# The last unit of a gated state-space scan: other places for the first batch's totals, the last squares and the row loads

## The chip, the cores and the metric

One Trainium2 chip, one core. The metric is the time on the device in microseconds, as the median of three runs; the kernel before took 2039.81 us (2033.04 to 2040.48).

## The reference

Two layers over x of 2 batches x 512 rows x 512 columns. The change lies in the second layer's mixer and in the sum at its end:

```python
proj = einsum('bsd,od->bso', rmsnorm(x), in_proj_w)      # gate, hidden/B/C, dt
hBC  = silu(causal_conv(hBC, conv_w, conv_b))            # 4 taps
# chunks of 128 rows, 128 heads of 64 in 8 groups, state 128
Y_diag = einsum('bcijh,bcjhp->bcihp', (C B^T) * L, hid * dt)
Y_off  = einsum('bclhn,bchpn,bhcl->bclhp', C, prev_states, exp(A_cs))
y  = Y_diag + Y_off + D_res
yg = y * silu(gate)
yg = yg * rsqrt(mean(yg * yg over the group's 1024 channels) + EPS)
s  = residual + einsum('bsd,od->bso', yg * gnorm_w, out_proj_w)
x  = x + s * g                                           # g = silu(feed-forward)
```

## The kernel before

The mixer runs over 16 units, one for each group of channels (8) and batch (2). A unit has eight slots, k = 0 to 7, one for each 128 of its 1024 channels, with 512 rows in four tiles. In a slot the kernel scans tile k, makes the states of k + 1, transposes k + 2, and multiplies the gated y of k - 1 with its slice of the output weights, each product in three passes of a high and a low part; meanwhile it projects and convolves the next unit. The outputs of a unit gather in four banks (`s_ps_o`), and the squares in `s_ssq`, which GpSimd adds slot by slot; a matmul with ones then sums them over the channels. The last unit (group 7, batch 1) has no next one to project. The first batch is complete once its own last unit's outputs are added in slot 0 of the last unit; in slots 2 to 5 GpSimd multiplies its four row tiles by g, and in slots 3 to 6 VectorE adds x (`dve_total`), with g and x loaded over weight buffers. Behind the last slot VectorE scales and adds the second batch's four tiles, and each is stored. A bank of PSUM is written again only after its reader has released it, and each engine follows one fixed order.

Of the kernel before, what the change touches and what calls it, by code (L numbers as in the profile page):

```python
# [9 lines left out]
ALU = mybir.AluOpType  # L10
ACT = mybir.ActivationFunctionType

P = 128
T = 1024
NT = T // P
D = 512
KD = D // P
NB = 2
SEQ = T // NB
TB = SEQ // P  # L20
# [15 lines left out]
KC = CG // P  # L36
# [1388 lines left out]
NLOAD = len(LOADS)  # L1425
# [29 lines left out]
def mixer(nc, a, acc, ident, ones, h_hi, h_lo, group_dram, acs_dram, x1_dram, g_dram, weights, out):  # L1455
# [13 lines left out]
    with ExitStack() as ctx:  # L1469
# [6 lines left out]
        par = sb("s_par", [P, 2, 66])  # L1476
# [124 lines left out]
        def bank(un, job):  # L1601
            return ps[:, bank_of(un, job), :]
# [35 lines left out]

        g_b = w_lo[:].rearrange("p b (h d) -> p (b h) d", d=D).bitcast(F32)

        def sp_back(sp, n):
            rows_of = slice(n * TB, (n + 1) * TB)
            if n == 0:
                sp.wait_ge(w_lo_ready, UNITS * NLOAD)
            if n == 0:
                sp.dma_start(x1_b, x1_dram[:, rows_of, :]).then_inc(back[n], 16)
            else:
                sp.dma_start(end_x1[:], x1_dram[:, TB:NT - 1, :]).then_inc(back[n], 16)
            if n == 0:
                sp.wait_ge(tile_ready, UNITS * NCONV)  # L1650
            else:
                for slot in weights.g_stored:
                    sp.wait_ge(slot, 16 * NT // 4)
            sp.dma_start(g_b if n == 0 else end_g[:], g_dram[:, rows_of, :]).then_inc(back[n], 16)

        def sp_back_last(sp):
            sp.wait_ge(out_ready, 1)
# [2 lines left out]
        def pool_product(pool, n, t):  # L1660

            pool.wait_ge(op_took, (UNITS - NB if n == 0 else UNITS - NB - 1) * TB + t + 1)
            pool.wait_ge(back[n], 32)
            nc.gpsimd.tensor_tensor(acc[:, n * TB + t, :], acc[:, n * TB + t, :],
                                    g_b[:, t, :] if n == 0 else end_g[:, t, :], ALU.mult).then_inc(product_ready, 1)

        def dve_total(dve, n, t):

            dve.wait_ge(product_ready, (t if n else TB + t) + 1)
            dve.wait_ge(back[n], 48 if n and t == TB - 1 else 32)  # L1670
            nc.vector.tensor_tensor(acc[:, n * TB + t, :], acc[:, n * TB + t, :],  # L1671
                                    x1_b[:, t, :] if n == 0 else end_x1[:, t % (TB - 1), :], ALU.add).then_inc(out_ready, 1)
# [36 lines left out]
        def sp_unit(sp, un):  # L1709
            v = un.ahead(1)  # L1710
            if not un.scans:
                sp.dma_start(mask[:], a["mask"]).then_inc(mask_loaded, 16)
            for k in range(KC):
                if not un.last:
                    if k == (2 if un.scans else 0):
                        sp_params(sp, v, None if un.first or not un.scans else un.u * KC)
                    for c in loads_of(k):
                        if un.scans or c >= 2:
                            sp_load(sp, v, c)
                elif k == 1:  # L1720
                    sp_back(sp, 0)
                if un.u == UNITS - NB - 1 and k == 1:
                    sp_back(sp, 1)
                if un.u == UNITS - NB and k == 5:
                    sp_back_last(sp)
                job = ("T", *divmod(k + 2, KC))
                if exists(un, job):
                    sp_rows(sp, un.ahead(job[1]), job[2], free=un.scans)
                if un.scans:
                    if not (un.first and k < 2):  # L1730

                        sp.wait_ge(wo_lo_ready, un.u * KC + k - 1)
                    sp.dma_start(wo_raw[:, k % 2, :], a["w_out"][bass.ds(un.g * KC + k, 1), :, :]
                                 .rearrange("o p n -> (o p) n")).then_inc(wo_loaded[k % 2], 16)

        def sp_last(sp):
            sp_out(sp, range(NT))
# [46 lines left out]
        def pe_op(pe, v, k, tiles, each=False):  # L1784
# [8 lines left out]
            if each or tiles[-1] == TB - 1:  # L1793
                mm.then_inc(op_done, 1)

        def pe_ssq(pe, v, dst):

            pe.wait_ge(ssq_ready, v.at(KC - 1, KC - 2))
            for t in range(TB):
                mm = nc.tensor.matmul(dst[:, 3 * P + t:3 * P + t + 1], ssq[:, t * P:(t + 1) * P], ones[:, 0:1], start=True, stop=True)  # L1800
            mm.then_inc(ssq_done, 1)

        def pe_diag(pe, v, k, dst):

# [54 lines left out]

        def pe_last(pe):  # L1860
            v = Unit(GROUPS - 1, 1)
            for t in range(TB):
                if t == 2:
                    pe.wait_ge(took["OFF"], v.at(KC, KC - 1))
                    pe_ssq(pe, v, bank(v, ("OFF", 0, KC - 1)))
                pe_op(pe, v, KC - 1, (t,), each=True)


# [62 lines left out]
        def act_y(act, un, k):  # L1931
            act.wait_ge(y_ready, un.at(KC, k))
            if not (un.first and k < 2):

                act.wait_ge(op_done, un.u * KC + k - 1)
            nc.scalar.activation(y_hi[:, k % 2, :], bank(un, ("DIAG", 0, k)), ACT.Copy,
                                 scale=par[:, un.b, 58 + k:59 + k]).then_inc(y_hi_ready, 1)

        def act_sq(act, un, k):

            if k >= 2:
                act.wait_ge(ssq_ready, un.u * (KC - 1) + max(k - 2, 1))
            elif not un.first:
                act.wait_ge(ssq_ready, un.u * (KC - 1))
            if un.last and k == KC - 1:
                act.wait_ge(y_lo_ready, un.at(KC, k))
            nc.scalar.activation(sq[:, k % 2, :], bank(un, ("DIAG", 0, k)), ACT.Square).then_inc(sq_ready, 1)  # L1947

        def act_wo(act, un, k):
            act.wait_ge(wo_loaded[k % 2], 16 * (un.u * (KC // 2) + k // 2 + 1))  # L1950
# [112 lines left out]
        def dve_skip(dve, v):  # L2063
            dve.wait_ge(par_loaded[v.b], 48 * (v.g + 1))
            nc.vector.tensor_scalar(skip4[:, v.b], par[:, v.b, 50:58], 4.0, None, ALU.mult).then_inc(skip_ready, 1)

        def dve_y_lo(dve, un, k):
            if un.last and k == KC - 1:
                dve.wait_ge(y_hi_ready, un.at(KC, k))
            else:  # L2070
                dve.wait_ge(sq_ready, un.at(KC, k))
            nc.vector.scalar_tensor_tensor(y_lo[:, k % 2, :], bank(un, ("DIAG", 0, k)), par[:, un.b, 58 + k:59 + k],  # L2072
                                           y_hi[:, k % 2, :].bitcast(F32), ALU.mult,
                                           ALU.subtract).then_inc(y_lo_ready, 1)

# [16 lines left out]
        def dve_out(dve, v):  # L2092
            dve_rrms(dve, v)
            for t in range(TB):
                dve_out_tile(dve, v, t)

        def dve_yoff(dve, un, k):

            dve.wait_ge(done["OFF"], un.at(KC, k))
            dve.wait_ge(scale_ready, un.at(HG, 2 * k + 1))  # L2100
            nc.vector.tensor_tensor(yoff[:], bank(un, ("OFF", 0, k))[:, 0:3 * P], scale[:, k % 2, :],  # L2101
                                    ALU.mult).then_inc(took["OFF"], 1)
# [9 lines left out]
        def dve_y_carried(dve, un, k):  # L2112
# [3 lines left out]
            dve.wait_ge(took["OFF"], un.at(KC, k))  # L2116
            nc.vector.tensor_tensor(y, y, yoff[:], ALU.add).then_inc(y_chain, 1)

        def dve_y_gated(dve, un, k):

            y = bank(un, ("DIAG", 0, k))
            dve.wait_ge(y_chain, (un.u * KC + k) * 2 + 2)
            nc.vector.tensor_tensor(y, y, gate[:, k, :], ALU.mult).then_inc(y_ready, 1)

        def dve_unit(dve, un):
            v = un.ahead(1)
# [2 lines left out]
            for k in range(KC):  # L2129
# [1 line left out]
                tile = channel_tile_before(un, k)  # L2131
                st = (un.ahead(st_job[1]), st_job[2], bank(un, st_job)) if exists(un, st_job) else None

                if un.scans:
                    dve_yoff(dve, un, k)
                if tile:
                    dve_conv(dve, *tile, 1)
# [23 lines left out]
                    dve_turn(dve, un.ahead(turn_job[1]), turn_job[2], bank(un, turn_job))  # L2161
                if k == 3 and not un.last:
                    dve_skip(dve, v)
                if k == 0 and un.scans and not un.first:
                    dve_out(dve, un.ahead(-1))
                if un.scans:
                    dve_y_lo(dve, un, k)
                if k == BC_SLOT and not un.last:
# [8 lines left out]
                    dve_silu(dve, v, B_AT, b_bank)  # L2177
                elif not un.last:
                    dve_gate(dve, v, k, bank(un, ("G", 1, k)))
                if un.u >= UNITS - NB and 3 <= k < 3 + TB:  # L2180
                    dve_total(dve, 1 - un.b, k - 3)

        def dve_last(dve):
            v = Unit(GROUPS - 1, 1)
# [44 lines left out]
        def pool_unit(pool, un):  # L2229
            v = un.ahead(1)  # L2230
            for k in range(KC):
                job = ("ST", *divmod(k + 1, KC))
                if not un.last:
                    for c in split_early(un, k):
                        pool_w(pool, v, c)
                if exists(un, job):
                    pool_m(pool, un.ahead(job[1]), job[2])
                if un.scans:
                    pool_wo(pool, un, k)
                    if k:  # L2240
                        pool_sum(pool, un, k)
                if not un.last:
                    for c in split_late(un, k):
                        pool_w(pool, v, c)
                if un.u >= UNITS - NB and 2 <= k < 2 + TB:
                    pool_product(pool, 1 - un.b, k - 2)

        def schedule(eng, unit, end):

# [137 lines left out]
```

## Time and profile before

| what | value |
|---|---|
| three runs | 2033.04, 2039.81, 2040.48 us |
| profiled execution | 2035.17 us, span 2032.8 us, mean granted TensorE clock 0.991 |
| busy: TensorE, VectorE, ScalarE, GpSimd | 1968.1, 1588.7, 1481.0, 1233.1 us |
| share of the chain that ended last | TensorE 75%, VectorE 2% |
| 1960 to 1975 us: TensorE, VectorE, ScalarE, GpSimd busy of 15 us | 9.90, 12.30, 10.26, 4.09 us |
| 1990 to 2005 us: the same | 11.36, 12.49, 12.74, 13.79 us |
| 2005 to 2015 us: TensorE busy, granted clock | 8.18 us of 10, 0.83 |
| 2024 to 2033 us: TensorE, VectorE busy of 9 us | 2.01, 5.47 us |
| GpSimd, mean of one: mask, split of the output weights, sum of squares | 1.297, 1.304, 1.296 us |

Times in the trace are counted from the start of the span. The last unit's scan begins at about 1959 us. In the timeline a row is an engine's instruction, or several alike in a row, with its start, its duration, its line in the kernel, its output and inputs; the bracket is the idle time before it and what ended it.

### The profile page before, as it was taken

What the parts mean: (1) busy time and instruction counts of PE and PEld (TensorE: products, weight loads), DVE (VectorE), ACT (ScalarE), POOL (GpSimd) and SP (SyncE); (2) the same over time, 40 slices, a digit from 0 to 9 for tenths busy, and PEclk for the clock granted to TensorE, in tenths of its full rate; (3) what the DMA queues carried; (4) which work ended last, traced back from release to release, by engine and by line L of the source; (5) the groups of instructions that cost most, each with busy time, mean ns of one, the idle gap of its engine ahead of it and who ended that gap; (6) DMA issues with size and microseconds to landing.
All of it is one profiled execution on the core that took longest, in us unless ns stands there. A gap on an engine that the chain in (4) does not pass through costs nothing.

```text
span 2032.8 us, 32833 instructions
## 1 busy us (share of the span) xinstructions
PE 1968.1 (97%) x10898; PEld 1582.2 (78%) x10898; DVE 1588.7 (78%) x2979; ACT 1481.0 (73%) x2970; POOL 1233.1 (61%) x852
## 2 busy tenths in 40 slices
PE   7998999898999999999999999999999999999987
PEld 6574666677888888888888888888888888888875
DVE  7757798756787877787788787878787878778877
ACT  5244766546787878787878787878787877878775
POOL 5643677543666665666666566565656566566756
PEclk9999999999999999999999999999999999999999
DMA  5615233443434343433333333333333334343432
GB/s 204 191 50 148 84 93 95 135 155 117 130 91 131 113 129 96 130 94 129 117 124 122 105 118 107 115 128 114 113 114 116 111 113 130 129 130 100 138 119 83
DMA packets 114472, 242.00 MB, mean 119 GB/s; under 512 B 23681, under 2 KB 24705, under 8 KB 113794
## 3 DMA queue, kind: packets, MB, share of 16 engines
q1 hardware_dynamic: 110466, 227.32, 35.4%
q0 software_dynamic: 3840, 12.59, 2.2%
q8 instruction: 89, 1.46, 0.3%
q14 instruction: 77, 0.63, 0.1%
HBM read 227.01 MB, written 12.85 MB: 118 GB/s over the span
## 4 chain that ended last, share of the span: by engine, by line
PE 75%; DVE 2%; issue 1%; ACT 0%; POOLq 0%; POOL 0%; DVEq 0%; ACTq 0%
PE s_ps L72 13%; PE s_ps L74 13%; PE s_ps L73 13%; PE s_ps L1810 6%; PE s_ps_o L74 6%; PE s_ps_o L72 6%; PE s_ps_o L73 6%; PE s_ps L1780 5%; PE s_ps L1818 4%; PE s_ps L1772 3%; PE s_ps L1800 1%; PE s_ps L1758 1%; DVE s_cv L2042 0%; PE s_ps L1764 0%; DVE xs L1671 0%
## 5 line engine op out<-in xcount | busy, mean ns | idle before, releaser
L2204 POOL TENSOR_TENSOR w_lo<-w_raw,w_hi 128x1024 fp32r<-128x1024 f32 x142 | 339.9, 2399 | 534.8 <-ACT w_hi L1873 534.8
L72 PE MATMUL s_ps<-h_hi,w_hi 128*128 128x512 f32 x1152 | 463.9, 403 | 5.2 <-DVE s_hid L2047 3.3
L74 PE MATMUL s_ps<-h_hi,w_lo 128*128 128x512 f32 x1152 | 451.2, 392 | 0.0
L73 PE MATMUL s_ps<-h_lo,w_hi 128*128 128x512 f32 x1152 | 449.7, 390 | 0.0
L2042 DVE SCALAR_TENSOR_TENSOR s_cv<-s_ps,s_par,s_cv 128x511 f32<-128x511 f32 (+2 forms) x480 | 355.6, 744 | 15.2 <-ACT s_cv L1916 9.4
L2221 POOL TENSOR_TENSOR s_lm<-s_lm,s_cbt 128x512 f32<-128x512 f32 x256 | 326.2, 1297 | 12.5 <-ACT s_lm L1898 12.5
L1891 ACT ACTIVATE s_lm<-s_rows,s_steps 128x128 f32<-128x128 f32 x1024 | 312.4, 390 | 0.4 <-PE s_ps L1810 0.4
L1916 ACT ACTIVATE s_cv<-s_ps,s_par 128x512 f32<-128x512 f32 x160 | 124.7, 779 | 222.9 <-PE s_ps L74 222.7
L72 PEld LDWEIGHTS s_ps<-h_hi,w_hi 128*128 128x128 f32 x1152 | 217.2, 189 | 51.6 <-DVE s_cT L2047 4.4
L74 PEld LDWEIGHTS s_ps<-h_hi,w_lo 128*128 128x128 f32 x1152 | 216.8, 188 | 47.7
L73 PEld LDWEIGHTS s_ps<-h_lo,w_hi 128*128 128x128 f32 x1152 | 217.6, 189 | 41.5
L2101 DVE TENSOR_TENSOR s_yoff<-s_ps,s_scale 128x384 f32<-128x384 f32 x128 | 71.3, 557 | 189.3 <-PE s_ps L1818 189.2
L72 PE MATMUL s_ps_o<-s_wo_hi,s_y_hi 128*128 128x512 f32 x512 | 212.7, 415 | 1.3 <-DVE s_y_lo L2072 1.3
L74 PE MATMUL s_ps_o<-s_wo_hi,s_y_lo 128*128 128x512 f32 x512 | 202.4, 395 | 0.0
L73 PE MATMUL s_ps_o<-s_wo_lo,s_y_hi 128*128 128x512 f32 x512 | 201.2, 393 | 0.0
L2226 POOL TENSOR_TENSOR s_wo_lo<-s_wo_raw,s_wo_hi 128x512 fp32r<-128x512 f32 x128 | 166.9, 1304 | 2.7 <-ACT s_wo_hi L1953 2.7
L2214 POOL TENSOR_TENSOR s_ssq<-s_ssq,s_sq 128x512 f32<-128x512 f32 x96 | 124.5, 1296 | 48.4 <-ACT s_sq L1947 48.4
L1873 ACT ACTIVATE w_hi<-w_raw 128x1024 fp32r<-128x1024 f32 x142 | 147.1, 1047 | 3.9 <-PE s_ps L74 3.9
L1898 ACT ACTIVATE s_lm<-s_lm 128x512 f32<-128x512 f32 x256 | 147.7, 625 | 2.9
L1810 PE MATMUL s_ps<-s_lm,s_hdt 128*64 128x128 f32 x2048 | 140.1, 279 | 0.0
L1906 ACT ACTIVATE s_scale<-s_rows 64x384 f32<-64x384 f32 x256 | 132.4, 517 | 3.2
L1922 ACT ACTIVATE s_ps<-s_cv 128x512 f32<-128x512 f32 x160 | 96.4, 602 | 46.0 <-DVE s_cv L2042 43.0
(283 smaller groups left out, 4113.8 us busy)
## 6 DMA issues: line engine op xcount, KB each, us to landing
w_raw<-in_w_in SPq DMA_DIRECT2D x144, 512.0 KB, 3.6
s_rows<-acs_dram SPq DMA_DIRECT2D x256, 256.0 KB, 4.4
s_wo_raw<-in_w_out SPq DMA_DIRECT2D x128, 256.0 KB, 3.4
w_raw<-in_gu_q SPq DMA_DIRECT2D x14, 512.0 KB, 3.6
f_d_q<-in_d_q SPq DMA_DIRECT2D x28, 256.0 KB, 2.7
f_d_w<-in_d_s SPq DMA_DIRECT2D x28, 256.0 KB, 3.5
table<-shifted SPq DMA_DIRECT2D x16, 256.0 KB, 2.6
xs<-in_x SPq DMA_DIRECT2D x8, 256.0 KB, 6.2
```

The lines of the kernel that those rows point to most:

```text
L72: nc.tensor.matmul(dst, l_hi, r_hi, start=start, stop=False)
L73: nc.tensor.matmul(dst, l_hi, r_lo, start=False, stop=False)
L74: return nc.tensor.matmul(dst, l_lo, r_hi, start=False, stop=stop)
L1810: mm = nc.tensor.matmul(dst[e * HP:(e + 1) * HP, c], hdt[:, k % 2, j, e * HP:(e + 1) * HP], lm[:, (2 * k + e) % 4, c], start=True, stop=True)
L1873: nc.scalar.activation(w_hi[:, slot, :], w_raw[:, slot, :], ACT.Copy).then_inc(w_hi_ready, 1)
L1891: ins = nc.scalar.activation(lm[:, h % 4, c], rows[:, h % 4, c], ACT.Relu, bias=steps[:, v.b, 2, i, h:h + 1], scale=-1.0)
L1898: nc.scalar.activation(lm[:, h % 4, :], lm[:, h % 4, :], ACT.Exp, scale=-1.0).then_inc(exp_ready, 1)
L1906: nc.scalar.activation(scale[e * HP:(e + 1) * HP, k % 2, :], rows[e * HP:(e + 1) * HP, h % 4, P:], ACT.Exp).then_inc(scale_ready, 1)
L2042: nc.vector.scalar_tensor_tensor(dst, src[:, 0:SEQ - d], par[:, v.b, 4 * j + 3 - d:4 * j + 4 - d], dst, ALU.mult, ALU.add).then_inc(conv_c ...
L2204: nc.gpsimd.tensor_tensor(w_lo[:, slot, :], w_raw[:, slot, :], w_hi[:, slot, :].bitcast(F32), ALU.subtract).then_inc(w_lo_ready, 1)
L2221: nc.gpsimd.tensor_tensor(lm[:, h % 4, :], lm[:, h % 4, :], cbt[:, v.b].rearrange("p c i -> p (c i)"), ALU.mult).then_inc(m_ready, 1)
L2226: nc.gpsimd.tensor_tensor(wo_lo[:, k % 2, :], wo_raw[:, k % 2, :], wo_hi[:, k % 2, :].bitcast(F32), ALU.subtract).then_inc(wo_lo_ready, 1)
```

## The change

The two loads for the first batch's end (`g_b`, `x1_b`) become two functions and are issued in slots 2 and 4 of the last unit, behind that slot's other loads, where both stood ahead of slot 1's. GpSimd's products move from slots 2 to 5 to slots 4 to 7. VectorE's totals move to slot 7: one ahead of y_off, one between the gating and y_lo, two behind y_lo. In slot 0 VectorE takes the y_off of slot 1 ahead of the previous unit's outputs. The gated y of the last slot is written to `s_tg` in SBUF rather than over its PSUM bank. GpSimd's last sum of squares goes: two rounds of four matmuls with ones, one over the sum to slot 6 ahead of the last output product, the other over the last slot's squares behind its first tile, add into one PSUM bank.

```diff
@@ -1638,20 +1638,20 @@
 
         g_b = w_lo[:].rearrange("p b (h d) -> p (b h) d", d=D).bitcast(F32)
 
-        def sp_back(sp, n):
-            rows_of = slice(n * TB, (n + 1) * TB)
-            if n == 0:
-                sp.wait_ge(w_lo_ready, UNITS * NLOAD)
-            if n == 0:
-                sp.dma_start(x1_b, x1_dram[:, rows_of, :]).then_inc(back[n], 16)
-            else:
-                sp.dma_start(end_x1[:], x1_dram[:, TB:NT - 1, :]).then_inc(back[n], 16)
+        def sp_back_g(sp, n):
             if n == 0:
                 sp.wait_ge(tile_ready, UNITS * NCONV)
             else:
                 for slot in weights.g_stored:
                     sp.wait_ge(slot, 16 * NT // 4)
-            sp.dma_start(g_b if n == 0 else end_g[:], g_dram[:, rows_of, :]).then_inc(back[n], 16)
+            sp.dma_start(g_b if n == 0 else end_g[:], g_dram[:, n * TB:(n + 1) * TB, :]).then_inc(back[n], 16)
+
+        def sp_back_x1(sp, n):
+            if n == 0:
+                sp.wait_ge(w_lo_ready, UNITS * NLOAD)
+                sp.dma_start(x1_b, x1_dram[:, 0:TB, :]).then_inc(back[n], 16)
+            else:
+                sp.dma_start(end_x1[:], x1_dram[:, TB:NT - 1, :]).then_inc(back[n], 16)
 
         def sp_back_last(sp):
             sp.wait_ge(out_ready, 1)
@@ -1660,7 +1660,7 @@
         def pool_product(pool, n, t):
 
             pool.wait_ge(op_took, (UNITS - NB if n == 0 else UNITS - NB - 1) * TB + t + 1)
-            pool.wait_ge(back[n], 32)
+            pool.wait_ge(back[n], 32 if n else 16)
             nc.gpsimd.tensor_tensor(acc[:, n * TB + t, :], acc[:, n * TB + t, :],
                                     g_b[:, t, :] if n == 0 else end_g[:, t, :], ALU.mult).then_inc(product_ready, 1)
 
@@ -1717,10 +1717,9 @@
                     for c in loads_of(k):
                         if un.scans or c >= 2:
                             sp_load(sp, v, c)
-                elif k == 1:
-                    sp_back(sp, 0)
                 if un.u == UNITS - NB - 1 and k == 1:
-                    sp_back(sp, 1)
+                    sp_back_x1(sp, 1)
+                    sp_back_g(sp, 1)
                 if un.u == UNITS - NB and k == 5:
                     sp_back_last(sp)
                 job = ("T", *divmod(k + 2, KC))
@@ -1732,6 +1731,10 @@
                         sp.wait_ge(wo_lo_ready, un.u * KC + k - 1)
                     sp.dma_start(wo_raw[:, k % 2, :], a["w_out"][bass.ds(un.g * KC + k, 1), :, :]
                                  .rearrange("o p n -> (o p) n")).then_inc(wo_loaded[k % 2], 16)
+                if un.last and k == 2:
+                    sp_back_g(sp, 0)
+                if un.last and k == 4:
+                    sp_back_x1(sp, 0)
 
         def sp_last(sp):
             sp_out(sp, range(NT))
@@ -1793,12 +1796,16 @@
             if each or tiles[-1] == TB - 1:
                 mm.then_inc(op_done, 1)
 
+        def pe_squares(src, dst, start, stop):
+            for t in range(TB):
+                mm = nc.tensor.matmul(dst[:, 3 * P + t:3 * P + t + 1], src[:, t * P:(t + 1) * P], ones[:, 0:1],
+                                      start=start and (stop or t == 0), stop=stop and (start or t == TB - 1))
+            return mm
+
         def pe_ssq(pe, v, dst):
 
             pe.wait_ge(ssq_ready, v.at(KC - 1, KC - 2))
-            for t in range(TB):
-                mm = nc.tensor.matmul(dst[:, 3 * P + t:3 * P + t + 1], ssq[:, t * P:(t + 1) * P], ones[:, 0:1], start=True, stop=True)
-            mm.then_inc(ssq_done, 1)
+            pe_squares(ssq, dst, True, True).then_inc(ssq_done, 1)
 
         def pe_diag(pe, v, k, dst):
 
@@ -1859,10 +1866,14 @@
 
         def pe_last(pe):
             v = Unit(GROUPS - 1, 1)
+            sums = bank(v, ("OFF", 0, KC - 1))
+            pe.wait_ge(took["OFF"], v.at(KC, KC - 1))
+            pe.wait_ge(ssq_ready, v.at(KC - 1, KC - 3))
+            pe_squares(ssq, sums, True, False)
             for t in range(TB):
-                if t == 2:
-                    pe.wait_ge(took["OFF"], v.at(KC, KC - 1))
-                    pe_ssq(pe, v, bank(v, ("OFF", 0, KC - 1)))
+                if t == 1:
+                    pe.wait_ge(sq_ready, v.at(KC, KC - 1))
+                    pe_squares(sq[:, (KC - 1) % 2, :], sums, False, True).then_inc(ssq_done, 1)
                 pe_op(pe, v, KC - 1, (t,), each=True)
 
 
@@ -1933,7 +1944,7 @@
             if not (un.first and k < 2):
 
                 act.wait_ge(op_done, un.u * KC + k - 1)
-            nc.scalar.activation(y_hi[:, k % 2, :], bank(un, ("DIAG", 0, k)), ACT.Copy,
+            nc.scalar.activation(y_hi[:, k % 2, :], gated(un, k), ACT.Copy,
                                  scale=par[:, un.b, 58 + k:59 + k]).then_inc(y_hi_ready, 1)
 
         def act_sq(act, un, k):
@@ -1942,9 +1953,7 @@
                 act.wait_ge(ssq_ready, un.u * (KC - 1) + max(k - 2, 1))
             elif not un.first:
                 act.wait_ge(ssq_ready, un.u * (KC - 1))
-            if un.last and k == KC - 1:
-                act.wait_ge(y_lo_ready, un.at(KC, k))
-            nc.scalar.activation(sq[:, k % 2, :], bank(un, ("DIAG", 0, k)), ACT.Square).then_inc(sq_ready, 1)
+            nc.scalar.activation(sq[:, k % 2, :], gated(un, k), ACT.Square).then_inc(sq_ready, 1)
 
         def act_wo(act, un, k):
             act.wait_ge(wo_loaded[k % 2], 16 * (un.u * (KC // 2) + k // 2 + 1))
@@ -2069,7 +2078,7 @@
                 dve.wait_ge(y_hi_ready, un.at(KC, k))
             else:
                 dve.wait_ge(sq_ready, un.at(KC, k))
-            nc.vector.scalar_tensor_tensor(y_lo[:, k % 2, :], bank(un, ("DIAG", 0, k)), par[:, un.b, 58 + k:59 + k],
+            nc.vector.scalar_tensor_tensor(y_lo[:, k % 2, :], gated(un, k), par[:, un.b, 58 + k:59 + k],
                                            y_hi[:, k % 2, :].bitcast(F32), ALU.mult,
                                            ALU.subtract).then_inc(y_lo_ready, 1)
 
@@ -2116,11 +2125,16 @@
             dve.wait_ge(took["OFF"], un.at(KC, k))
             nc.vector.tensor_tensor(y, y, yoff[:], ALU.add).then_inc(y_chain, 1)
 
+        def gated(un, k):
+            return tg[:] if un.last and k == KC - 1 else bank(un, ("DIAG", 0, k))
+
         def dve_y_gated(dve, un, k):
 
-            y = bank(un, ("DIAG", 0, k))
             dve.wait_ge(y_chain, (un.u * KC + k) * 2 + 2)
-            nc.vector.tensor_tensor(y, y, gate[:, k, :], ALU.mult).then_inc(y_ready, 1)
+            if un.last and k == KC - 1:
+                dve.wait_ge(took["G"], UNITS * KC)
+            nc.vector.tensor_tensor(gated(un, k), bank(un, ("DIAG", 0, k)), gate[:, k, :],
+                                    ALU.mult).then_inc(y_ready, 1)
 
         def dve_unit(dve, un):
             v = un.ahead(1)
@@ -2131,7 +2145,9 @@
                 tile = channel_tile_before(un, k)
                 st = (un.ahead(st_job[1]), st_job[2], bank(un, st_job)) if exists(un, st_job) else None
 
-                if un.scans:
+                if un.last and k == KC - 1:
+                    dve_total(dve, 0, 0)
+                if un.scans and not (un.last and k == 1):
                     dve_yoff(dve, un, k)
                 if tile:
                     dve_conv(dve, *tile, 1)
@@ -2161,8 +2177,12 @@
                     dve_turn(dve, un.ahead(turn_job[1]), turn_job[2], bank(un, turn_job))
                 if k == 3 and not un.last:
                     dve_skip(dve, v)
+                if un.last and k == 0:
+                    dve_yoff(dve, un, 1)
                 if k == 0 and un.scans and not un.first:
                     dve_out(dve, un.ahead(-1))
+                if un.last and k == KC - 1:
+                    dve_total(dve, 0, 1)
                 if un.scans:
                     dve_y_lo(dve, un, k)
                 if k == BC_SLOT and not un.last:
@@ -2177,8 +2197,11 @@
                     dve_silu(dve, v, B_AT, b_bank)
                 elif not un.last:
                     dve_gate(dve, v, k, bank(un, ("G", 1, k)))
-                if un.u >= UNITS - NB and 3 <= k < 3 + TB:
-                    dve_total(dve, 1 - un.b, k - 3)
+                if un.u == UNITS - NB and 3 <= k < 3 + TB:
+                    dve_total(dve, 1, k - 3)
+                if un.last and k == KC - 1:
+                    dve_total(dve, 0, 2)
+                    dve_total(dve, 0, 3)
 
         def dve_last(dve):
             v = Unit(GROUPS - 1, 1)
@@ -2237,13 +2260,15 @@
                     pool_m(pool, un.ahead(job[1]), job[2])
                 if un.scans:
                     pool_wo(pool, un, k)
-                    if k:
+                    if k and not (un.last and k == KC - 1):
                         pool_sum(pool, un, k)
                 if not un.last:
                     for c in split_late(un, k):
                         pool_w(pool, v, c)
-                if un.u >= UNITS - NB and 2 <= k < 2 + TB:
-                    pool_product(pool, 1 - un.b, k - 2)
+                if un.u == UNITS - NB and 2 <= k < 2 + TB:
+                    pool_product(pool, 1, k - 2)
+                if un.last and k >= TB:
+                    pool_product(pool, 0, k - TB)
 
         def schedule(eng, unit, end):
```

## Rows read from the trace of the kernel before

**Rows 1.** Timeline of VectorE, slots 3 and 4; start us, duration us.

```profile
1986.62 0.55 DVE L2101 TENSOR_TENSOR s_yoff<-s_ps,s_scale 128x384 f32<-128x384 f32 x1
...
1993.15 1.20 DVE L1671 TENSOR_TENSOR xs<-xs,w_raw 128x512 f32<-128x512 f32 x1
1994.27 0.55 DVE L2101 TENSOR_TENSOR s_yoff<-s_ps,s_scale 128x384 f32<-128x384 f32 x1
```

**Rows 2.** Timeline of all engines, from the last gating on.

```profile
2019.08 0.70 DVE L2123 TENSOR_TENSOR s_ps<-s_ps,s_gate 128x512 f32<-128x512 f32 x1
...
2022.06 1.29 POOL L2214 TENSOR_TENSOR s_ssq<-s_ssq,s_sq 128x512 f32<-128x512 f32 x1 [3.57 <-ACT s_sq L1947]
...
2023.49 1.02 PE L1800 MATMUL s_ps<-ones,s_ssq 128*128 128x1 f32 x8 [0.43 <-POOL s_ssq L2214]
...
2025.20 1.41 DVE L2193 SCALAR_TENSOR_TENSOR s_end_g<-s_ps_o,s_rrms,s_end_g 128x512 f32<-128x512 f32 x2
```

**Rows 3.** Groups of instructions from 1920 us on; busy us, mean ns, idle.

```profile
L2221 POOL TENSOR_TENSOR s_lm<-s_lm,s_cbt 128x512 f32<-128x512 f32 x20 | 25.3, 1289 | 8.2 <-ACT s_lm L1898 8.2
```

## The prediction

> TensorE is busy for 97% of the whole span, but the change touches only the last unit, some 75 us, and there no engine is full: the slots go round a loop in which VectorE takes y_off, TensorE makes the states, the output products and the transposes, and VectorE takes those and then y_lo, the total and the next y_off. The chain of waits runs through the totals of the first batch. Each costs 1.12 us from its start to the y_off behind it [rows 1], and three of the four stand so in slots 3 to 5. They leave these slots: about 3.4 us. The fourth stood right ahead of slot 7's y_off, where the new first total stands: nothing gained. The second total goes between the last gating and y_lo, where VectorE idled 0.76 us; it may cost up to 0.4 us.
>
> At the end, the last gating stops at 2019.78, and the first output tile starts at 2025.20, 5.42 us later, behind squares that wait for y_lo, GpSimd's 1.29 us addition and the reduction of 1.02 us [rows 2]. In the new order y_hi and the squares end 1.3 us after the gating, y_lo after about 1.9 us, and the first output tile's 0.7 us of matmuls and half the reduction bring it to 3.1 us; two totals of 0.68 us behind y_lo end at 3.3 us; the mean, root and reciprocal add 0.65 us. So 4.0 us, a gain of 1.4 us. The eight VectorE operations on the tiles and the stores stay.
>
> Slots 0 and 1 gain little: y_off leads the outputs, but it must now wait for its own matmuls where it waited for the states; the weight row that ScalarE awaited for 3.83 us comes sooner, but VectorE and TensorE set that slot. I take 0.3 us. Sum: 5 us, a quarter of a per cent. The three runs before spread over 7 us, with the middle one near the top, so I put the new time at 2034.0 us, between 2027.0 and 2040.0 us.
>
> The strongest way to the other side: GpSimd, with two masks of 1.29 us [rows 3], a split, a sum and a product, needs 6.4 us of a slot that shrinks to 6.5 us; products now fall in slots 4 to 7, and if each then delays a slot by 1.7 us while the late stores queue, the gain is lost and the time is about 2042 us.
>
> Chances: faster by over 0.5% 0.10, within 0.5% 0.87, slower by over 0.5% 0.03.

## The result, and the profile after

Some names first. `y_off` is VectorE's scaled copy of the scan's product with the earlier state; the states, the output matmuls and the transposes are TensorE's work of a slot. The gating multiplies y by the gate. `y_hi` (ScalarE) and `y_lo` (VectorE) are the high and low parts of the gated y that the output matmuls take. A total is VectorE's addition of x to one row tile, a product is GpSimd's multiplication of that tile by g.

The kernel after took 2030.46 us (median of 12 runs, 2025.53 to 2034.61), beside 2036.72 us of the kernel before (12 runs on the same occasions). The ratio is 0.9977, with a 95% interval of 0.9967 to 0.9988: faster by 0.23%, which is within half a per cent.

The head of the page after:

```profile
span 2028.8 us, 32847 instructions
## 1 busy us (share of the span) xinstructions
PE 1962.6 (97%) x10906; PEld 1577.3 (78%) x10906; DVE 1585.7 (78%) x2979; ACT 1480.5 (73%) x2970; POOL 1230.7 (61%) x851
```

The spans differ by 4.0 us, but in the profile after the last unit's first y_off comes 1.97 us later (1961.64 us, where it was 1959.67), behind work that the change leaves alone (in the eight profiles below it comes between 1959.39 and 1967.19 us). From that y_off to the end it takes 67.16 us after and 73.13 us before: 5.97 us less. Cut at the y_offs of the slots, at the end of the last gating and where VectorE begins to scale the first output tile (`s_end_g`), the last unit of the two profiles and of the six experiments below divides so (us, starts and ends taken from the timelines):

| kernel | y_off 0 to 2 | 2 to 3 | 3 to 6 | 6 to 7 | 7 to gating | gating to tile | tile to end | sum |
|---|---|---|---|---|---|---|---|---|
| before | 20.42 | 6.53 | 22.97 | 7.65 | 2.54 | 5.42 | 7.60 | 73.13 |
| after | 18.26 | 6.53 | 19.60 | 7.65 | 2.54 | 4.93 | 7.65 | 67.16 |
| before, totals moved | 20.43 | 6.54 | 19.60 | 7.65 | 2.55 | 6.59 | 7.65 | 71.01 |
| after, loads first | 20.24 | 8.08 | 19.60 | 7.66 | 2.53 | 4.95 | 7.65 | 70.71 |
| after, y_off behind | 21.40 | 6.53 | 19.60 | 7.66 | 2.53 | 6.32 | 7.87 | 71.91 |
| after, second total behind y_lo | 18.24 | 6.54 | 19.60 | 7.65 | 2.54 | 5.67 | 7.85 | 68.09 |
| before, y_off ahead and loads late | 18.22 | 6.53 | 22.97 | 7.65 | 2.54 | 5.41 | 7.63 | 70.95 |
| before, new squares alone | 20.08 | 8.10 | 24.20 | 7.65 | 2.54 | 4.13 | 7.81 | 74.51 |

Each row is one profile. The timed runs don't size the parts: of the seven changed kernels only the kernel after and the one with the second total behind y_lo have a ratio whose interval lies wholly below 1.

VectorE's timeline after, slots 3 and 4, answers to [rows 1]:

```profile
1986.43 0.55 DVE L2110 TENSOR_TENSOR s_yoff<-s_ps,s_scale 128x384 f32<-128x384 f32 x1
...
1992.29 0.75 DVE L2081 SCALAR_TENSOR_TENSOR s_y_lo<-s_ps,s_par,s_y_hi 128x512 fp32r<-128x512 f32 x1
1992.96 0.55 DVE L2110 TENSOR_TENSOR s_yoff<-s_ps,s_scale 128x384 f32<-128x384 f32 x1
```

y_off follows y_lo with nothing between, and a slot takes 6.53 us where it took 7.65 us.

The timeline of all engines after, from the last gating on, answers to [rows 2]:

```profile
2015.53 0.69 DVE L2136 TENSOR_TENSOR s_tg<-s_ps,s_gate 128x512 f32<-128x512 f32 x1
2016.13 1.26 POOL L1664 TENSOR_TENSOR xs<-xs,w_lo 128x512 f32<-128x512 f32 x1
2016.14 1.81 DVE L1671 TENSOR_TENSOR xs<-xs,w_raw 128x512 f32<-128x512 f32 x1
...
2017.87 0.74 DVE L2081 SCALAR_TENSOR_TENSOR s_y_lo<-s_tg,s_par,s_y_hi 128x512 fp32r<-128x512 f32 x1
...
2019.52 0.95 PE L1801 MATMUL s_ps<-ones,s_sq 128*128 128x1 f32 x8
...
2021.15 1.41 DVE L2216 SCALAR_TENSOR_TENSOR s_end_g<-s_ps_o,s_rrms,s_end_g 128x512 f32<-128x512 f32 x2
```

GpSimd's addition is gone, but the second total stands ahead of y_lo and takes 1.81 us beside GpSimd's last product.

GpSimd's timeline after, slots 4 and 5, shows the unit that [rows 3] priced:

```profile
1998.87 1.28 POOL L2237 TENSOR_TENSOR s_ssq<-s_ssq,s_sq 128x512 f32<-128x512 f32 x1 [1.50 <-ACT s_sq L1956]
2000.11 1.29 POOL L1664 TENSOR_TENSOR xs<-xs,w_lo 128x512 f32<-128x512 f32 x1
2001.34 2.56 POOL L2244 TENSOR_TENSOR s_lm<-s_lm,s_cbt 128x512 f32<-128x512 f32 x2
2003.85 1.27 POOL L2249 TENSOR_TENSOR s_wo_lo<-s_wo_raw,s_wo_hi 128x512 fp32r<-128x512 f32 x1
2005.40 1.28 POOL L2237 TENSOR_TENSOR s_ssq<-s_ssq,s_sq 128x512 f32<-128x512 f32 x1 [0.28 <-ACT s_sq L1956]
```

With a product it still waits 0.28 us for ScalarE: the work, 6.25 us from start to start, fits into the slot of 6.53 us.

The windows of slot 1, before and then after; behind the bounds and the length come busy times with counts of TensorE, its weight loads, VectorE, ScalarE and GpSimd, then the granted clock, the DMA share and GB/s:

```profile
1969.67:1971.67 2.00, 0.00 (x0) 0.00 (x0) 2.00 (x4) 0.51 (x1) 1.86 (x2) 1.00 0.91 345
1971.67:1973.67 2.00, 1.07 (x8) 1.03 (x9) 0.97 (x3) 0.00 (x0) 0.63 (x1) 1.00 1.03 386
1973.67:1975.67 2.00, 2.00 (x7) 1.57 (x6) 1.97 (x7) 1.66 (x5) 0.95 (x1) 0.55 0.78 297
```

```profile
1971.64:1973.64 2.00, 0.38 (x4) 0.19 (x2) 2.00 (x4) 2.00 (x7) 1.86 (x2) 1.00 0.63 254
1973.64:1975.64 2.00, 0.96 (x4) 0.85 (x5) 2.00 (x6) 1.98 (x7) 1.89 (x2) 1.00 0.01 4
1975.64:1977.64 2.00, 2.00 (x10) 1.56 (x10) 1.78 (x5) 0.46 (x2) 0.00 (x0) 1.00 0.25 95
```

Before, ScalarE stands idle beside a full DMA queue and TensorE's clock then falls to 0.55; after, ScalarE goes on and the clock stays full. TensorE's pauses ahead of slot 1's output matmuls, one line before and then two after:

```profile
1972.60 0.94 PE L1780 MATMUL s_ps<-s_hdd,s_b_l 128*128 128x128 f32 x6 [3.52 <-DVE s_yoff L2101]
```

```profile
1971.09 0.94 PE L1783 MATMUL s_ps<-s_hdd,s_b_l 128*128 128x128 f32 x6
...
1974.68 0.47 PE L72 MATMUL s_ps_o<-s_wo_hi,s_y_hi 128*128 128x512 f32 x1 [2.66 <-DVE s_y_lo L2081]
```

The states of slot 2 waited for the y_off of slot 1, which frees their bank. Before, that made one pause of 3.52 us; after, they follow at once, and the pause of 2.66 us comes behind them.

### The profile page after: what moved, and what is told of

Read it like the earlier page. It is cut to its first block, busy times and chain, and to the rows that moved or that the text cites. A ratio compares the mean times of both kernels' runs of the same rounds, so it can differ in the third digit from the quotient of the medians.

```text
span 2028.8 us, 32847 instructions
## 1 busy us (share of the span) xinstructions
PE 1962.6 (97%) x10906; PEld 1577.3 (78%) x10906; DVE 1585.7 (78%) x2979; ACT 1480.5 (73%) x2970; POOL 1230.7 (61%) x851
## 4 chain that ended last, share of the span: by engine, by line
PE 75%; DVE 2%; issue 1%; ACT 0%; DVEq 0%; ACTq 0%
PE s_ps L72 13%; PE s_ps L74 13%; PE s_ps L73 13%; PE s_ps L1817 6%; PE s_ps_o L74 6%; PE s_ps_o L72 6%; PE s_ps_o L73 6%; PE s_ps L1783 5%; PE s_ps L1825 4%; PE s_ps L1775 3%; PE s_ps L1801 1%; PE s_ps L1761 1%; DVE s_cv L2051 0%; PE s_ps L1767 0%; DVE s_yoff L2110 0%
```

## Experiments

### The totals moved, on the kernel before

```diff
-                if un.u >= UNITS - NB and 2 <= k < 2 + TB:
-                    pool_product(pool, 1 - un.b, k - 2)
+                if un.u == UNITS - NB and 2 <= k < 2 + TB:
+                    pool_product(pool, 1, k - 2)
+                if un.last and k >= TB:
+                    pool_product(pool, 0, k - TB)
...
+                if un.last and k == KC - 1:
+                    dve_total(dve, 0, 0)
```

This total stands ahead of y_off; the second goes between the gating and y_lo and the other two behind y_lo, as in the kernel after.

> The kernel before with one part of the change: the products in slots 4 to 7 and the totals in slot 7, as in the kernel after; the loads, y_off, the squares and the last gating stay as before. Theory: the three totals in slots 3 to 5 were worth 3.4 us, so from slot 3's y_off to slot 6's it takes 19.6 us (22.97 before, 19.60 after). Rival: with the row loads and ScalarE as before, part of that would not come, and this stretch stays above 20.5 us. At the end the second total now delays y_lo, and the old chain of squares follows it: from the end of the last gating to the first output tile about 6.4 us (5.42 before, 4.93 after), if the new squares are worth about 1.5 us; 4.9 us if they are worth nothing. Slots 0 to 2 as before: 20.4 us from slot 0's y_off to slot 2's, with output matmuls 0.43 us apart in slot 1, if the order of y_off and the loads sets the granted clock there. Time about 2.4 us under the kernel before.

Measured: 2036.35 us, ratio 0.999 (0.998 to 1.0). From slot 3's y_off to slot 6's it takes 19.60 us, to the hundredth what the whole change gives. At the end the first tile comes at 6.59 us. Its VectorE timeline behind the last gating, then the first of the matmuls there, the reduction and GpSimd's last product:

```profile
2016.07 0.68 DVE L1671 TENSOR_TENSOR xs<-xs,w_raw 128x512 f32<-128x512 f32 x1
2016.91 0.75 DVE L2072 SCALAR_TENSOR_TENSOR s_y_lo<-s_ps,s_par,s_y_hi 128x512 fp32r<-128x512 f32 x1 [0.16 <-ACT s_y_hi L1936]
...
2020.96 0.69 DVE L1671 TENSOR_TENSOR xs<-xs,w_raw 128x512 f32<-128x512 f32 x1 [2.70 <-POOL xs L1664]
```

```profile
2017.81 0.63 PE L72 MATMUL s_ps_o<-s_wo_hi,s_y_hi 128*128 128x512 f32 x1 [2.08 <-DVE s_y_lo L2072]
...
2020.36 1.71 PE L1800 MATMUL s_ps<-ones,s_ssq 128*128 128x1 f32 x8
```

```profile
2019.66 1.27 POOL L1664 TENSOR_TENSOR xs<-xs,w_lo 128x512 f32<-128x512 f32 x1
```

What follows: in the trace the three totals are worth 3.37 us, without the rest; the timed ratio does not stand clear of 1. The second total in the same place took 0.68 us here, since GpSimd's last product came only later, and delayed y_lo by nothing: it is the product beside it that makes 1.81 us of it. The expected delay of y_lo did not occur; the end is long because the clock was low from the first output matmul on (0.63 us each), with the reduction at 1.71 us where it was 1.02 us [rows 2].

### The loads first, on the kernel after

```diff
+                elif k == 1:
+                    sp_back_x1(sp, 0)
+                    sp_back_g(sp, 0)
...
-                if un.last and k == 2:
-                    sp_back_g(sp, 0)
-                if un.last and k == 4:
-                    sp_back_x1(sp, 0)
...
-            pool.wait_ge(back[n], 32 if n else 16)
+            pool.wait_ge(back[n], 32)
```

> The kernel after with both loads of rows back ahead of slot 1's other loads, as before. The change took 2.16 us from slot 0's y_off to slot 2's (20.42 to 18.26 us). Theory: that comes from y_off ahead of the outputs (0.83 us) and from the clock granted to the output matmuls of slot 1 (0.23 us apart where they were 0.43 us, 1.33 us), and both follow the order on VectorE; so this kernel keeps 18.3 us, though ScalarE waits some 4 us for the weight row. Rival: the weight row that came late held ScalarE and so the slot; then ScalarE's y_hi of slot 1 comes late and the stretch takes 19.5 us or more. The rest as after: 4.9 us from the gating to the first output tile.

Measured: 2035.44 us, ratio 0.9989 (0.9976 to 1.0002). The rival held: 20.24 us to slot 2's y_off, and then 8.08 us for slot 2. The timeline of ScalarE and VectorE in slot 1, and windows at slot 2:

```profile
1978.80 0.63 ACT L1961 ACTIVATE s_wo_hi<-s_wo_raw 128x512 fp32r<-128x512 f32 x1 [3.90 <-DMA s_wo_raw<-in_w_out]
...
1982.76 0.69 ACT L1946 ACTIVATE s_y_hi<-s_ps,s_par 128x512 fp32r<-128x512 f32 x1
...
1983.96 0.75 DVE L2080 SCALAR_TENSOR_TENSOR s_y_lo<-s_ps,s_par,s_y_hi 128x512 fp32r<-128x512 f32 x1 [1.89 <-ACT s_sq L1955]
```

```profile
1982.39:1984.39 2.00, 0.19 (x4) 0.00 (x0) 0.43 (x1) 1.98 (x5) 0.38 (x1) 1.00 0.34 107
...
1986.39:1988.39 2.00, 2.00 (x7) 1.54 (x6) 1.96 (x7) 1.98 (x7) 2.00 (x3) 0.50 0.09 26
```

The weight row, issued only once g's load had been let through, held ScalarE; its y_hi started 2.5 us after the gating (1980.24 to 1982.76), VectorE waited 1.89 us for the squares, and the clock fell one slot later than before, behind a second pause of 2.65 us at slot 2's states. In this profile the new order with the old loads brings nothing to slot 3's y_off: 28.32 us, where the kernel before took 26.95 us.

### y_off of slot 1 behind the outputs, on the kernel after

```diff
-                if un.scans and not (un.last and k == 1):
+                if un.scans:
                     dve_yoff(dve, un, k)
...
-                if un.last and k == 0:
-                    dve_yoff(dve, un, 1)
```

> The kernel after with y_off of slot 1 behind the previous unit's outputs again, as before; the loads stay late. Theory: the order on VectorE made the 2.16 us, so from slot 0's y_off to slot 2's it takes 20.4 us, with output matmuls of slot 1 0.43 us apart again. If the order is worth only its wait and the clock is a matter of chance or of something else, it takes 19.1 us with matmuls 0.23 us apart. Rival, the loads: 18.3 us. The rest as after. Time about 2 us over the kernel after.

Measured: 2037.23 us, ratio 0.999 (0.9981 to 1.0). 21.40 us to slot 2's y_off, a microsecond above every theory. TensorE's timeline at the states of slot 2, and a window:

```profile
1980.14 1.65 PE L1783 MATMUL s_ps<-s_hdd,s_b_l 128*128 128x128 f32 x6 [3.52 <-DVE s_yoff L2110]
```

```profile
1979.19:1981.19 2.00, 1.05 (x5) 1.05 (x6) 0.89 (x2) 1.98 (x7) 1.88 (x2) 0.50 0.10 41
```

TensorE had nothing to do for 3.52 us, as before, and here the clock was low from the states on (1.65 us where they take 0.94 us) and through nine of the twelve output matmuls. In this profile the late loads without the new order bring nothing either: 27.93 us to slot 3's y_off. What they bring at a full clock it does not show; the 19.1 us of the expectation, which would be a gain of 1.3 us, was not seen.

### The second total behind y_lo, on the kernel after

```diff
-                if un.last and k == KC - 1:
-                    dve_total(dve, 0, 1)
                 if un.scans:
                     dve_y_lo(dve, un, k)
...
                 if un.last and k == KC - 1:
+                    dve_total(dve, 0, 1)
                     dve_total(dve, 0, 2)
```

> The kernel after with the second total behind y_lo in slot 7 together with the third and fourth, where it stood between the last gating and y_lo. After, that total took 1.81 us beside GpSimd's last product, y_lo started 1.65 us behind the gating where 0.76 us were possible, and the first output tile came at 4.93 us. Theory: y_lo starts at 0.8 us, the total takes under 0.8 us of its own since GpSimd is done by then or nearly, and the first output tile comes at about 4.2 us. Rival: VectorE's work sets the end, whatever its order, and it stays at 4.9 us. Slots 0 to 6 as after, 18.3 us from slot 0's y_off to slot 2's, so the clock in slot 1 is seen once more in the same order.

Measured: 2031.83 us, ratio 0.9967 (0.9955 to 0.9978). VectorE's timeline behind the gating, then TensorE's first output matmul and its reduction:

```profile
2017.27 0.93 DVE L2081 SCALAR_TENSOR_TENSOR s_y_lo<-s_tg,s_par,s_y_hi 128x512 fp32r<-128x512 f32 x1 [0.79 <-ACT s_y_hi L1947]
2018.12 1.88 DVE L1671 TENSOR_TENSOR xs<-xs,w_raw 128x512 f32<-128x512 f32 x3
2021.50 0.16 DVE L2087 TENSOR_SCALAR s_meansq<-s_ps 128x4 f32<-128x4 f32 x1 [1.49 <-PE s_ps L1801]
```

```profile
2018.35 0.76 PE L72 MATMUL s_ps_o<-s_wo_hi,s_y_hi 128*128 128x512 f32 x1 [1.50 <-DVE s_y_lo L2081]
...
2019.76 1.70 PE L1801 MATMUL s_ps<-ones,s_sq 128*128 128x1 f32 x8
```

y_lo came at 0.79 us as expected, 0.86 us sooner than after, and the three totals took 1.88 us together, done 1.49 us before the mean. y_lo itself took 0.93 us, for 0.74 us after, so the first output matmul came 0.66 us sooner (1.87 us behind the gating for 2.53 us). The expected 4.2 us to the first tile did not show, since the clock was already low at the first matmul: from there to the mean it took 3.15 us (2018.35 to 2021.50), after 1.76 us (2018.75 to 2020.51). VectorE's work does not set this end; the clock of one execution hides what the order gives, and the timed ratio can't tell the two kernels apart. Slots 0 to 2 took 18.24 us, with a full clock again.

### y_off ahead and the loads late, on the kernel before

```diff
-                elif k == 1:
-                    sp_back(sp, 0)
...
+                if un.last and k == 2:
+                    sp_back_g(sp, 0)
+                if un.last and k == 3:
+                    sp_back_x1(sp, 0)
...
-                if un.scans:
+                if un.scans and not (un.last and k == 1):
                     dve_yoff(dve, un, k)
...
+                if un.last and k == 0:
+                    dve_yoff(dve, un, 1)
                 if k == 0 and un.scans and not un.first:
                     dve_out(dve, un.ahead(-1))
```

> The kernel before with the two parts of the change that lie in slots 0 to 4: y_off of slot 1 ahead of the previous unit's outputs, and the loads of rows behind slot 2's and slot 3's weight rows (x comes in slot 3 here, since the first total needs it there). Totals, products, squares and the last gating as before. Undone one at a time, each part cost more than both had brought: from slot 0's y_off to slot 3's the kernel before takes 26.95 us, the kernel after 24.79 us, with the loads first 28.32 us, with y_off behind 27.93 us. Theory: the two parts bring their 2.2 us only together, since TensorE is then never long enough without work for its clock to fall; so this kernel takes 18.25 us to slot 2's y_off and 24.8 us to slot 3's, with output matmuls 0.23 us apart in slots 1 and 2. Rival: the granted clock falls by chance in some executions, or the totals' place had a hand in it; then this stretch shows matmuls 0.43 us apart and takes 26 us or more. Totals: 22.97 us from slot 3's to slot 6's y_off. End 5.42 us from the last gating to the first output tile, up to 1.4 us more if the clock is low there.

Measured: 2036.58 us, ratio 0.9992 (0.9977 to 1.0008). 18.22 us to slot 2's y_off and 24.75 us to slot 3's: both parts together bring 2.20 us, where neither alone had brought anything in its one profile. Windows of slot 1:

```profile
1974.00:1976.00 2.00, 0.01 (x1) 0.04 (x1) 2.00 (x5) 2.00 (x8) 2.00 (x3) 1.00 0.12 49
1976.00:1978.00 2.00, 2.00 (x9) 1.68 (x10) 1.97 (x7) 1.26 (x4) 0.84 (x1) 1.00 0.05 18
```

The clock stayed full, though TensorE stood idle for the first 2 us, in a pause of 2.66 us. My reason, that it is then never long without work, is not shown by this: the pause of 3.52 us is gone, but the same 2.66 us stand in the kernel after and in the one with the second total behind y_lo, with a full clock too.

### The new squares alone, on the kernel before

The edit is the change's own `pe_squares`, `gated`, `act_sq`, `pe_last` and the `pool_sum` left out in the last slot, with the order, the loads, the products and the totals as before.

> The kernel before with only the end of the change: the last gated y in SBUF, and the last squares summed by matmuls in PSUM rather than by GpSimd. Slots 0 to 6 as before: 20.42 us to slot 2's y_off with output matmuls of slot 1 0.43 us apart, 26.95 us to slot 3's. Theory: no total stands in the last slot here, so y_lo starts 0.8 us behind the gating, the first output tile's matmuls and the reduction end at about 3.4 us, and the first tile comes at 4.0 to 4.1 us at full clock (5.42 us before), so the new squares are worth 1.4 us and the two totals took 0.9 us of it back. Rival: the reduction of eight matmuls behind the first tile costs what GpSimd's addition did, and it stays above 4.8 us at full clock. With output matmuls at 0.43 us either theory adds up to 1.4 us.

Measured: 2038.41 us, ratio 1.0005 (0.999 to 1.0019). The first tile came at 4.13 us: the squares are worth 1.29 us. VectorE's timeline from the last gating on, and windows of slots 1 and 2:

```profile
2021.57 0.69 DVE L2135 TENSOR_TENSOR s_tg<-s_ps,s_gate 128x512 f32<-128x512 f32 x1
2023.05 0.75 DVE L2080 SCALAR_TENSOR_TENSOR s_y_lo<-s_tg,s_par,s_y_hi 128x512 fp32r<-128x512 f32 x1 [0.79 <-ACT s_y_hi L1946]
...
2026.39 1.59 DVE L2206 SCALAR_TENSOR_TENSOR s_end_g<-s_ps_o,s_rrms,s_end_g 128x512 f32<-128x512 f32 x2
```

```profile
1974.00:1976.00 2.00, 2.00 (x11) 1.65 (x10) 1.93 (x7) 2.00 (x7) 1.29 (x1) 1.00 0.61 236
...
1982.00:1984.00 2.00, 2.00 (x6) 1.59 (x5) 1.93 (x7) 1.90 (x6) 2.00 (x2) 0.50 0.00 0
```

Slots 0 to 6 did not go as before, though nothing in them was changed: the clock was full in slot 1 and low in slot 2 (8.10 us for 6.53) and again in slot 5 (8.90 us for 7.65). With slot 1 at full clock it still took 20.08 us to slot 2's y_off, since VectorE waited 1.17 us for ScalarE's squares. So the code of the kernel before takes 28.18 us to slot 3's y_off in one profile and 26.95 us in another: the two parts tried alone, at 28.32 and 27.93 us, are not to be called slower than it.

## Why the prediction was right, and where its steps missed

The forecast time, 2034.0 us with a range of 2027.0 to 2040.0 us, held the measured 2030.46 us, and "within 0.5%" at 0.87 was the outcome (0.23% faster). The range is wide: it holds the 2036.72 us of the kernel before too. The forecast sum of 5 us stands beside 5.97 us between the two profiles from the last unit's first y_off on, and beside a ratio of 0.9977 (0.9967 to 0.9988), which is 4.7 us. That the sum came near is in part luck: slots 0 to 2 gave 1.86 us more than forecast and the end 0.91 us less. The sizes below are read from traces, one profile for each kernel; timed, none of the parts alone stands clear of the kernel before (the totals alone moved: 2036.35 us, ratio 0.999, 0.998 to 1.0). A slot is measured from one y_off to the next, VectorE's scaled copy of the scan's product with the earlier state; y_lo is the low part of the gated y, on which the output matmuls wait last; a total is VectorE's addition of x to one row tile of the first batch.

**The main cause: the totals out of slots 3 to 5.** The prediction took 1.12 us for each of three. The stretch from slot 3's y_off to slot 6's fell from 22.97 to 19.60 us, by 3.37 us, and with the products and totals alone moved, on the kernel before, it fell to 19.60 us as well. This is more than half of the gain. All five kernels with the totals moved took 19.60 us here, and the kernel before with only slots 0 to 2 changed took 22.97 us. That the fourth total gains nothing, because the new first total takes its place, was right: 7.65 or 7.66 us between the last two y_offs in every kernel.

**Slots 0 to 2: 0.3 us was forecast, 2.16 us came.** The step that failed said that y_off, put ahead of the outputs, would wait for its own matmuls instead, and that VectorE and TensorE set the slot whatever ScalarE awaits. In the trace after, y_off follows the transposed copies at once, at 1970.48 us: its matmuls had ended at 1970.04 us. The states of slot 2 are then ready when VectorE comes to them, 1.10 us sooner counted from slot 0's y_off; the other 1.06 us came behind them, where the clock was low before and full after.

And ScalarE did matter. With both row loads ahead of slot 1's other loads it waits 3.73 to 3.90 us for the row of output weights; in the two such profiles with a full clock in slot 1, slot 2's y_off came only after 20.08 us in the old order of VectorE and 20.24 us in the new one, where the new order with the late loads took 18.22 to 18.26 us. To slot 3's y_off the kernel before, and two kernels with the same code there, took 26.95, 26.97 and 28.18 us; the new order with the early loads took 28.32 us, the late loads with the old order 27.93 us, and both together 24.75 to 24.79 us in three kernels, one of them the kernel before with nothing else changed. So neither half alone showed a gain, each in one profile; what the late loads alone bring at a full clock was not seen.

The rest is TensorE's clock: it fell to half (windows of 2 us at 0.50 to 0.60 granted, that is the level of 1.2 GHz) in slot 1 or 2 in all five profiles that lacked one of the two parts, and in none of the three that had both. By the Trainium skill, "TensorE: Matmul & The Clock Gate", section "Part 1: The HAM clock gate", the gate has two levels and follows how busy the engine was of late, on a timer of its own that a kernel's start does not set. The trace agrees with the two levels (1.00 and 0.50), and it fits a timer that the code does not set that the same code showed its low stretch in slot 1 in two profiles and in slot 2 in a third. What idle time is enough to bring it on is left open. In the old order TensorE paused once for 3.52 us ahead of slot 1's output matmuls, and the clock was low there in three of four profiles; in the new order the states of slot 2 run first and the pause behind them is 2.66 us, and the clock was full there in four of four. But it fell in slot 2 behind a pause of 2.65 us with the early loads, and in the third profile of the old code behind one of 1.94 us. That the shorter pause is what kept it full is therefore argued, not shown.

**The end: 1.4 us was forecast, 0.49 us came.** Two terms were too small. The first is the total put between the gating and y_lo: at most 0.4 us was allowed, and it delayed y_lo by 0.89 us (1.65 for 0.76 us). The second is the sum of the last squares: the prediction took half the reduction of 1.02 us for it, and the second round of four matmuls, which the trace shows as eight, took 0.95 us. The new squares alone, on the kernel before and without a total ahead of y_lo, brought the first output tile from 5.42 to 4.13 us behind the last gating, a gain of 1.29 us; the forecast had 4.0 us with up to 0.4 us of delay already in it.

The total took 1.81 us beside GpSimd's product of 1.26 us, and 0.68 us in the same place where that product came later. It ended 0.56 us behind the product's end (2017.39 to 2017.95), as if it had run only from there. The Trainium skill, "SBUF — State Buffer", section "Who interferes with whom", says this of a VectorE instruction with two inputs in SBUF and a GpSimd instruction that reads SBUF: the second to issue waits until the first is through. The trace agrees: both started within 0.01 us of each other, and one paid for the other. With this total put behind y_lo, y_lo came at 0.79 us and the first output matmul 0.66 us sooner; but the clock was low in that profile, the matmuls and the reduction took 3.15 us for 1.76 us, and the first tile came at 5.67 us, so the gain was not seen at the end.

**The other side did not come.** The strongest way to a loss was that GpSimd's work of 6.4 us would not fit a slot of 6.5 us. It was sized nearly rightly, at 6.25 us measured, and it fitted: in slot 5 GpSimd still waited 0.28 us for ScalarE's squares, and the slots kept their 6.53 us. The eight VectorE operations on the tiles and the stores stayed, at 7.65 us for 7.60 us. That was right too.

## What to carry to other kernels

Work that only has to be done by the end should leave a loop whose slots run through the engine that does it; its price there is the time from its start to the start of the next operation (1.12 us for a total here), and it can be read off before trying. Where a large load and a reordering act on the same slot, try them together before dropping either: here neither showed a gain alone, and both together brought 2.16 us or more to slot 3's y_off. Don't lay a VectorE operation with two inputs in SBUF beside a GpSimd operation just ahead of something that waits: a total so placed took 1.81 us for 0.68 us.

## What was not expected of the hardware

The granted clock changes what one profile shows by more than most parts of this change. With a low stretch of the clock slot 2 took 8.08 or 8.10 us for 6.53 us and slot 5 once 8.90 us for 7.65 us, while slot 6 of the kernel before kept its 7.65 us through a stretch at half clock; the output matmuls came 0.43 us apart for 0.23 us, and the reduction took 1.70 us for 0.95 us. Behind the last gating the same code took 4.93 us to the first tile in the profile after and 6.32 us in the kernel after with y_off put back, because the clock was low from the first matmul in the latter. Of the eight profiles, three had the clock low from the first matmul behind the last gating, three from a later one, and two not at all; so a gain of 0.8 us there can be read only from the rows ahead of the matmuls.
